# Scoring the short query tile in the first of a step's two rounds

## The chip, the cores and the metric

The program runs on one core of a Trainium2 chip. The metric is the device time of one execution in microseconds (us). Three executions of the kernel before took 2605.16 to 2609.96 us, with a median of 2608.5 us; the profiled one took 2606.21 us.

## The reference, cut to what matters

One transformer layer over x of shape (2, 2048, 256): causal attention with 16 heads of 64, rotary position coding, an ALiBi bias and a softmax, then layer norms and a gated feed-forward network. The change touches only the attention core:

```python
scores = jnp.einsum('bhqd,bhkd->bhqk', q, k) / jnp.sqrt(jnp.float32(f))
scores = scores + alibi[None]                      # rel * slope of the head * 8
scores = jnp.where(causal == 0, -1000000000.0, scores)
weights = jax.nn.softmax(scores, axis=-1)
attn = jnp.einsum('bhqk,bhkd->bhqd', weights, v)
```

The rest is q, k, v = x·w_qkv ahead of it, and attn·w_out, `_layernorm`, and the feed-forward layers behind it. All of it stays as it is.

## The kernel before

The kernel has three stages: the projection of q, k and v (to about 303 us), attention (303 to about 1825 us), and the output projection with the feed-forward network. In the attention stage the 16 heads go in 8 pairs for each of 2 batch rows, so 16 pairs; of a pair's two heads one lies on partitions 0 to 63 and one on 64 to 127. Queries go in tiles of 128. A step takes two query tiles of a pair: the "long" one (kind 0, `query_tile` 8+k, so 9+k tiles of keys) and the "short" one (kind 1, query tile 7-k, so 8-k tiles of keys), with k = 0 to 7 the step's place in the pair. Together they always have 17 tiles of keys. That makes 8 steps for a pair and 128 in all.

The keys of a query tile are cut into units of at most 512 (`score_units`): 384 and 256 at the end where a tile of 128 would be left over. A step always has 5 units. For each unit and both heads TensorE (PE in the profile) forms the scores in three passes (L968; q and k are split into a high and a low part), into one of 7 PSUM banks for each head. VectorE (DVE) adds the bias, keeps the running minimum and writes the row to SBUF (L888; the "ISA" rows of the order below, each followed by the read of its accumulator). ScalarE (ACT) takes the exponential of the whole row of one tile and head (L819). TensorE transposes the weights in groups of up to four tiles (L979), ScalarE or VectorE copies each group out of PSUM (L828, L918), and TensorE multiplies with v (L1012). The row sums are inverted (L897), spread over the columns in `inv_rows` (L901), transposed (L989), copied by ScalarE (L838), and VectorE scales the output with them (L910).

The order of the work is written out. TensorE runs, in an iteration that turns the weights of step s:

- round 0: scores of step s+1 (the units of `round_units(s+1, 0)`), products with v for step s-1 (the long tile's first 8 tiles), the turn of the long tile's first 8 tiles of step s (4 groups);
- round 1: the other units of step s+1, the other products of step s-1, the other 6 groups of step s, and at last the turn of `inv_rows` (L989).

`ENTRIES` lists these 21 uses of a bank for each iteration (10 scores, 4 + 6 groups, 1 inverse), and a use takes bank place mod 7: it waits until the use 7 places ahead of it has been read out (`ring_wait`). VectorE goes in the same order (bias of round 0, two copies, bias of round 1, the inverse, the scaling of the step before, two copies; in the steps k = 2, 5, 7 also the reduction `reduce_piece` at L924). ScalarE's order is: exponentials of the long tile (one for each head), 2 copies, exponentials of the short tile, 4 copies, the copy of the inverse. `exp` waits with a count of `biased` for the last unit of its tile.

GpSimd (POOL) prepares the next pair beside it (`make_pair`): when q and k have landed (L719 on the queue of SyncE, issued at a pair's first step behind the stores L686 that wait for L910), it makes the bias rows (L749), rounds q and k to their high parts (L774, L775), and subtracts (L781), each in two halves; L781 is two subtractions for each half.

Of the kernel before, what the change touches and what calls it, by code (L numbers as in the profile page):

```python
# [46 lines left out]
def query_tile(step, kind):  # L47

    k = step % STEPS
    return STEPS - 1 - k if kind else STEPS + k  # L50


def width(t):

    return P * (t + 1)


def score_units(t):

    units = [(k0, min(BANK, width(t) - k0)) for k0 in range(0, width(t), BANK)]  # L60
    if len(units) > 1 and units[-1][1] == P:

        k0 = units[-2][0]
        units[-2:] = [(k0, 3 * P), (k0 + 3 * P, 2 * P)]
    return units

ROUNDS = 2
STEP_UNITS = 5  # L70
CUT_UNITS = CUT_GROUPS = 2


def round_units(step, r):

    units = [(kind, c) for kind in range(2) for c in range(len(score_units(query_tile(step, kind))))]
    assert len(units) == STEP_UNITS
    return [(kind, c, STEP_UNITS * step + i) for i, (kind, c) in enumerate(units) if (i >= CUT_UNITS) == (r == 1)]


def turn_groups(t):

    return [(k, min(4, t + 1 - k)) for k in range(0, t + 1, 4)]


def round_groups(step, r):

    groups = [(step, kind, h, g) for kind in range(2) for h in range(2)
              for g in range(len(turn_groups(query_tile(step, kind))))]
    return [e for e in groups if (e[1] == 1 or e[3] >= CUT_GROUPS) == (r == 1)]  # L90
# [5 lines left out]
for _s in range(-1, ALL_STEPS):  # L96
    for _r in range(ROUNDS):
        if _s + 1 < ALL_STEPS:
            ENTRIES += [("s", u, h) for _, _, u in round_units(_s + 1, _r) for h in range(2)]
        if _s >= 0:  # L100
            ENTRIES += round_groups(_s, _r)
            if _r == ROUNDS - 1:
                ENTRIES.append(("i", _s))
# [6 lines left out]
def by_act(e):  # L110

    if e[0] == "i":
        return True
    step, kind, h, g = e
    if kind == 0 and g < CUT_GROUPS:
        return h == 1
    return round_groups(step, 1).index(e) not in (1, 3)
# [440 lines left out]
def attention(nc, ins, qk_dram, v_dram, attn_dram, slab_dram, lo_max, low, high, tables_in):  # L558
# [5 lines left out]
    with ctx:  # L564
# [60 lines left out]
        def rows_of(step, kind):  # L625

            return rows[kind][:, step % 2]

        def bank(e):

            return PLACE[e] % RING
# [23 lines left out]
        def steps(step):  # L655

            return 0 <= step < ALL_STEPS
# [147 lines left out]
        @block.scalar  # L805
        def _(act):
            act.preload_act_table(ACT.Exp)

            def exp(step, kind):
                t = query_tile(step, kind)  # L810
                if steps(step - 1):

                    act.wait_ge(inverted, step)
                units = STEP_UNITS * step + (STEP_UNITS if kind else len(score_units(t)))
                last = len(score_units(t)) - 1
                for head in range(2):
                    act.wait_ge(biased, 2 * units - 1 + head)
                    r = rows_of(step, kind)[:, head, 0:width(t)]
                    act.activation(r, r, ACT.Exp, bias=row_min[:, t, head, last:last + 1], scale=-1.0,  # L819
                                   accum_out=row_sum[:, kind, head:head + 1]).then_inc(exped, 1)  # L820

            def evacuate(step, r):
                for e in round_groups(step, r):
                    if by_act(e):
                        _, kind, head, g = e
                        k0, k = turn_groups(query_tile(step, kind))[g]
                        act.wait_ge(turned, TURN_PLACE[e] + 1)
                        act.activation(pt[kind][:, head, k0:k0 + k, :],  # L828
                                       ps[:, bank(e), 0:k * P].rearrange("p (k c) -> p k c", k=k),
                                       ACT.Copy).then_inc(out_by_act, 1)  # L830

            def copy_inverse(step):
                e = ("i", step)
                act.wait_ge(turned, TURN_PLACE[e] + 1)

                if steps(step - 1):
                    act.wait_ge(normed, step)
                act.activation(inv_wide[:], ps[:, bank(e), 0:2 * P].rearrange("p (a c) -> p a c", a=2), ACT.Copy) \  # L838
                    .then_inc(out_by_act, 1)

            for i, (lo, hi) in enumerate(FIRST_KEYS):
                act.activation(k_hi[:, 0, lo:hi], k_lo[:, 0, lo:hi].bitcast(F32), ACT.Copy)
                for qlo, qhi in FIRST_QUERIES[i]:
                    last = act.activation(q_hi[:, 0, qlo:qhi], q_lo[:, 0, qlo:qhi].bitcast(F32), ACT.Copy)
                last.then_inc(first_high, 1)
                if i == 0:
                    at = slice(S - hi, S - lo)
                    act.activation(bias[:, 0, 1, at], rel[:, at], ACT.Copy, scale=slopes[:, 1:2]).then_inc(first_bias, 1)
            for step in range(ALL_STEPS):
                exp(step, 0)  # L850
                evacuate(step, 0)
                exp(step, 1)
                evacuate(step, 1)
                copy_inverse(step)

        @block.vector
        def _(dve):
# [19 lines left out]
            def add_bias(step, r):  # L877
                for kind, c, unit in round_units(step, r):
                    t = query_tile(step, kind)
                    k0, w = score_units(t)[c]  # L880
                    off = S - width(t) + k0
                    for head in range(2):
                        if head == 0:
                            dve.wait_ge(scored, unit + 1)
                        if c:

                            dve.wait_ge(biased, 2 * unit + head - 1)
                        dve.tensor_tensor_reduce(  # L888
                            rows_of(step, kind)[:, head, k0:k0 + w], ps[:, bank(("s", unit, head)), 0:w],
                            bias[:, of_pair(step) % 2, head, off:off + w],  # L890
                            1.0, row_min[:, t, head, c - 1:c] if c else 3.0e38, ALU.add, ALU.min,
                            row_min[:, t, head, c:c + 1]).then_inc(biased, 1)
# [54 lines left out]
        def _(pe):  # L947
            def score(step, r):
                n, m = of_pair(step), of_pair(step) % 2
                for kind, c, unit in round_units(step, r):  # L950
                    t = query_tile(step, kind)
                    k0, w = score_units(t)[c]
                    if c == 0:
                        if n:
                            pe.wait_ge(pair_ready, len(FIRST_KEYS) - 1 + n)
                        else:
                            pe.wait_ge(first_ready, 2)
                            made = next(i for i, steps_made in enumerate(FIRST_STEPS) if step < steps_made)
                            if made:
                                pe.wait_ge(pair_ready, made)  # L960
                    for head in range(2):
                        ring_wait(pe, ("s", unit, head))
                    q = slice(t * P, (t + 1) * P)
                    keys = slice(k0, k0 + max(2 * P, w))
                    for i, (a, b) in enumerate(((q_hi, k_hi), (q_hi, k_lo), (q_lo, k_hi))):
                        for head in range(2):
                            part = slice(head * DH, (head + 1) * DH)
                            last = pe.matmul(ps[:, bank(("s", unit, head)), 0:max(2 * P, w)], a[part, m, q], b[part, m, keys],  # L968
                                             start=i == 0, stop=i == 2)
                    last.then_inc(scored, 1)  # L970
# [46 lines left out]
            for step in range(-1, ALL_STEPS + 1):  # L1017
                for r in range(ROUNDS):
                    if steps(step + 1):
# [643 lines left out]
```

## Time and profile before

| | before |
|---|---|
| median of 3 executions | 2608.5 us |
| profiled execution | 2606.21 us, span 2604.4 us |
| TensorE busy | 2528.3 us, 97% |
| VectorE busy | 1725.7 us, 66% |
| ScalarE busy | 1368.4 us, 53% |
| GpSimd busy | 699.0 us, 27% |
| mean granted TensorE clock | 0.993 |

How to read it: busy is the time in which an engine ran an instruction that does work. TensorE's matmuls overlap and their ends are modelled, so a short wait may lie wholly under the modelled end of the matmul before it and show as no idle time. The stretch between two places of the program, read from the start times of instructions, shows such waits too. A timeline row gives the start, the time taken, the engine, the line, the operation with its output and input, its shape, a count where several were merged, and in brackets the engine's idle time ahead of it with what ended it.

### The profile page before, as it was taken

The page shows a single profiled execution, that of the slowest core. Times are in us where ns is not written, and L with a number is a line of the kernel's source. Part 1 is how long each engine was busy: PE and PEld are TensorE (multiplying, and loading weights), DVE is VectorE, ACT ScalarE, POOL GpSimd, SP SyncE. Part 2 cuts the span into 40 slices and gives each one's busy share as a digit, 9 for nine tenths or more (in the row PEclk, how much of TensorE's full clock was granted, in tenths as well). Part 3 has the DMA queues.
Part 4 walks back from the last instruction along what each step waited for, and adds up shares of the span by engine and source line. Part 5 has one row for each costly group of instructions (what it writes and reads, how often), then busy time and mean ns, then how long its engine had stood idle before and what let it go on. Part 6 is the DMA issues. An engine that isn't in the chain of part 4 may idle for free. (4 is left out here: it accounts for less than half of the span.)

```text
span 2604.4 us, 57172 instructions
## 1 busy us (share of the span) xinstructions
PE 2528.3 (97%) x22246; PEld 2155.7 (83%) x22246; DVE 1725.7 (66%) x4485; ACT 1368.4 (53%) x2451; POOL 699.0 (27%) x488
## 2 busy tenths in 40 slices
PE   7999799999999999999999999999799999999998
PEld 5788688888888888888888888888688888888887
DVE  7888777777777777777877777777531722723613
ACT  2100266666666666666666666666343444434432
POOL 5666634224314414404413422400110000010000
PEclk9999999999999999999999999999899999999999
DMA  5667612212202212211221221221443544445434
GB/s 175 200 207 232 216 32 86 89 34 88 86 32 90 85 42 80 86 68 62 76 73 58 89 86 34 88 103 34 136 170 144 203 158 175 169 160 199 143 145 147
DMA packets 145281, 298.40 MB, mean 115 GB/s; under 512 B 22132, under 2 KB 65268, under 8 KB 137080
## 3 DMA queue, kind: packets, MB, share of 16 engines
q1 hardware_dynamic: 132440, 277.14, 30.7%
q10 hardware_dynamic: 12576, 17.58, 2.4%
q8 instruction: 185, 3.03, 0.5%
q14 instruction: 80, 0.66, 0.1%
HBM read 198.17 MB, written 96.47 MB: 113 GB/s over the span
## 5 line engine op out<-in xcount | busy, mean ns | idle before, releaser
L828 ACT ACTIVATE long_pt<-ps_ring 128x512 f32<-128x512 f32 (+1 forms) x448 | 243.1, 574 | 457.0 <-PE ps_ring L979 456.1
L888 DVE CUSTOM_DVE_ANT_0 long_rows<-ps_ring,bias,row_min 128x512 f32<-128x512 f32 (+2 forms) x640 | 398.3, 667 | 84.4 <-PE ps_ring L968 84.4
L979 PE MATMUL ps_ring<-ident,long_rows 128*128 128x128 f32 x3200 | 413.3, 278 | 6.4 <-ACT long_rows L819 6.1
L819 ACT ACTIVATE long_rows<-long_rows,row_min 128x1152 f32<-128x1152 f32 (+7 forms) x256 | 415.6, 1636 | 3.1 <-DVE row_min L888 3.1
L1012 PE MATMUL ps_v<-long_pt,v 128*64 128x128 f32 x6400 | 405.7, 277 | 0.0
L1012 PEld LDWEIGHTS ps_v<-long_pt,v 128*64 128x64 f32 x6400 | 344.1, 137 | 72.1 <-issue 63.3
L979 PEld LDWEIGHTS ps_ring<-ident,long_rows 128*128 128x128 f32 x3200 | 344.1, 140 | 59.2 <-issue 56.8
L918 DVE COPY long_pt<-ps_ring 128x512 f32<-128x512 f32 (+1 forms) x448 | 258.0, 600 | 86.4 <-PE ps_ring L979 83.6
L792 POOL CAST piece_hi<-piece 128x512 fp32r<-128x512 f32 x48 | 30.4, 633 | 943.1 <-DVE lo_max L924 485.9
L968 PE MATMUL ps_ring<-high 64*128 64x512 f32 (+2 forms) x1280 | 260.0, 401 | 18.0 <-DVE low L871 11.8
L888 DVE CUSTOM_DVE_ANT_0 long_rows<-ps_ring,bias 128x512 f32<-128x512 f32 x256 | 166.7, 689 | 144.7 <-PE ps_ring L968 144.7
L1301 ACT ACTIVATE hid<-ps_m,s_hid 128x512 f32<-128x512 f32 x128 | 88.3, 690 | 284.0 <-PE ps_m L1478 284.0
L968 PE MATMUL ps_ring<-low,high 64*128 64x512 f32 (+2 forms) x1280 | 233.4, 359 | 0.0
L968 PE MATMUL ps_ring<-high,low 64*128 64x512 f32 (+2 forms) x1280 | 233.3, 359 | 0.0
L455 DVE SCALAR_TENSOR_TENSOR prods<-ps_p,b_qk,tables 128x512 f32<-128x512 f32 x256 | 175.1, 745 | 38.4 <-PE ps_p L529 29.4
L1477 PE MATMUL ps_m<-ha_hi,high 128*128 128x512 f32 x512 | 199.5, 390 | 0.0
L1478 PE MATMUL ps_m<-ha_lo,high 128*128 128x512 f32 x512 | 199.2, 389 | 0.0
L1477 PE MATMUL ps_m<-hb_hi,high 128*128 128x512 f32 x512 | 199.2, 389 | 0.0
L1478 PE MATMUL ps_m<-low,high 128*128 128x512 f32 x512 | 199.2, 389 | 0.0
L819 ACT ACTIVATE short_rows<-short_rows,row_min 128x1024 f32<-128x1024 f32 (+7 forms) x256 | 196.1, 775 | 0.0
L749 POOL TENSOR_SCALAR bias<-rel,slopes 128x1024 f32<-128x1024 f16 (+2 forms) x64 | 176.3, 2764 | 66.1 <-DMA low<-qk_scratch 54.0
L968 PEld LDWEIGHTS ps_ring<-high 64*128 64x128 f32 x1280 | 121.7, 185 | 73.2 <-issue 48.8
(128 smaller groups left out, 4832.2 us busy)
## 6 DMA issues: line engine op xcount, KB each, us to landing
high<-slab_scratch SPq DMA_DIRECT2D x200, 512.0 KB, 4.4
low<-qk_scratch SPq DMA_DIRECT2D x32, 1024.0 KB, 7.3
qk_scratch<-turned_qk SPq DMA_DIRECT2D x256, 64.0 KB, 2.1
qk_scratch<-turned_qk ACTq DMA_DIRECT2D x256, 64.0 KB, 2.3
v_scratch<-v_rows SPq DMA_DIRECT2D x16, 1024.0 KB, 4.4
v<-v_scratch SPq DMA_DIRECT2D x16, 1024.0 KB, 6.3
attn_scratch<-o_turned SPq DMA_DIRECT2D x256, 64.0 KB, 1.6
piece<-in_slabs SPq DMA_DIRECT2D x48, 256.0 KB, 3.8
```

Of the source, the lines that this page charges most:

```text
L455: op = dve.scalar_tensor_tensor(prods[:, u % 2, 2 * half + f, :], ps[:, n % 8, :], b_qk[:, x, half, g:g + 1], tables[:, x, (f + half) % 2, ...
L749: return pool.tensor_scalar(bias[:, n % 2, head, at], rel[:, at], slopes[:, 2 * n + head:2 * n + head + 1], None, ALU.mult)
L819: act.activation(r, r, ACT.Exp, bias=row_min[:, t, head, last:last + 1], scale=-1.0, accum_out=row_sum[:, kind, head:head + 1]).then_inc(e ...
L828: act.activation(pt[kind][:, head, k0:k0 + k, :], ps[:, bank(e), 0:k * P].rearrange("p (k c) -> p k c", k=k), ACT.Copy).then_inc(out_by_ac ...
L888: dve.tensor_tensor_reduce(rows_of(step, kind)[:, head, k0:k0 + w], ps[:, bank(("s", unit, head)), 0:w], bias[:, of_pair(step) % 2, head, ...
L918: dve.tensor_copy(pt[kind][:, head, k0:k0 + k, :], ps[:, bank(e), 0:k * P].rearrange("p (k c) -> p k c", k=k)).then_inc(out_by_dve, 1)
L968: last = pe.matmul(ps[:, bank(("s", unit, head)), 0:max(2 * P, w)], a[part, m, q], b[part, m, keys], start=i == 0, stop=i == 2)
L979: last = pe.transpose(ps[:, bank(e), j * P:(j + 1) * P], rows_of(step, kind)[:, head, (k0 + j) * P:(k0 + j + 1) * P], ident[:])
L1012: last = pe.matmul(ps_v[d, kind, :], v[:, n % 2, k, d], pt[kind][:, head, k, :], start=k == 0, stop=k == t)
L1301: act.activation(hid[:, n % 2, :], ps_m[:, n % 4, :], ACT.Gelu, scale=s_hid[:, 2 + layer, m:m + 1]).then_inc(gelu_ready, 1)
L1477: pe.matmul(out, wh, hi[:, k, half_cols(half)], start=k == 0, stop=False)
L1478: last = pe.matmul(out, wh, lo[:, k, half_cols(half)], start=False, stop=k == tiles - 1 and not lo_weights)
```

## The change

The units of a step are listed short tile first and then the long one, and the first three of the five go to round 0, the last two to round 1. So round 0 holds all units of the short tile (two for k = 0 to 3, one for k = 4 to 7) and the long tile's first one or two units; round 1 holds the long tile's last two. Before, round 0 held the long tile's first two units and round 1 its other one or two and the short tile's. The counts in `exp` follow: the long tile's last unit is now the last of the step. A blank line moves every later line by one (L968 becomes L969).

```diff
 ROUNDS = 2
 STEP_UNITS = 5
-CUT_UNITS = CUT_GROUPS = 2
+CUT_UNITS, CUT_GROUPS = 3, 2
...
-    units = [(kind, c) for kind in range(2) for c in range(len(score_units(query_tile(step, kind))))]
+    units = [(kind, c) for kind in (1, 0) for c in range(len(score_units(query_tile(step, kind))))]
...
-                units = STEP_UNITS * step + (STEP_UNITS if kind else len(score_units(t)))
+                units = STEP_UNITS * step + (len(score_units(t)) if kind else STEP_UNITS)
```

On TensorE, in the iteration that turns a pair's last step (k = 7) and scores the next pair's first. Before, from the turn of the step before it:

```order
L989 MATMUL ps_ring<-ident,inv_rows 128x128 x2
L968 MATMUL ps_ring<-high 128x512 x2
L968 MATMUL ps_ring<-low,high 128x512 x2
L968 MATMUL ps_ring<-high,low 128x512 x2
L968 MATMUL ps_ring<-high 128x384 x2
L968 MATMUL ps_ring<-low,high 128x384 x2
L968 MATMUL ps_ring<-high,low 128x384 x2
L1012 MATMUL ps_v<-long_pt,v 64x128 x16
L979 MATMUL ps_ring<-ident,long_rows 128x128 x16
L968 MATMUL ps_ring<-high 128x256 x2
```

The same place now:

```order
L990 MATMUL ps_ring<-ident,inv_rows 128x128 x2
L969 MATMUL ps_ring<-high 128x512 x2
L969 MATMUL ps_ring<-low,high 128x512 x2
L969 MATMUL ps_ring<-high,low 128x512 x2
L969 MATMUL ps_ring<-high 128x512 x2
L969 MATMUL ps_ring<-low,high 128x512 x2
L969 MATMUL ps_ring<-high,low 128x512 x2
L969 MATMUL ps_ring<-high 128x512 x2
L969 MATMUL ps_ring<-low,high 128x512 x2
L969 MATMUL ps_ring<-high,low 128x512 x2
L1013 MATMUL ps_v<-long_pt,v 64x128 x16
L980 MATMUL ps_ring<-ident,long_rows 128x128 x16
```

Between the turn of the inverse and the turn of the long tile there were two units, of 512 and 384 keys, and are now three of 512.

On VectorE, in the same iteration, the twelve rows that end with the scaling of the output (`piece_lo` is a part of the weights of a later stage, reduced at L924). Before:

```order
L888 ISA row_min 128x1
L888 ISA short_rows,row_min<-ps_ring,bias 128x512
L888 ISA row_min 128x1
L888 ISA short_rows,row_min<-ps_ring,bias 128x512
L888 ISA row_min 128x1
L888 ISA short_rows,row_min<-ps_ring,bias,row_min 128x512
L888 ISA row_min 128x1
L888 ISA short_rows,row_min<-ps_ring,bias,row_min 128x512
L888 ISA row_min 128x1
L897 RECIPROCAL row_inv<-row_sum 128x4
L901 COPY inv_rows<-row_inv 128x256
L910 TENSOR_TENSOR o_turned<-ps_v,inv_wide 128x256
```

Now:

```order
L925 TENSOR_REDUCE lo_max<-piece_lo 128x1
L889 ISA long_rows,row_min<-ps_ring,bias,row_min 128x384
L889 ISA row_min 128x1
L889 ISA long_rows,row_min<-ps_ring,bias,row_min 128x384
L889 ISA row_min 128x1
L889 ISA long_rows,row_min<-ps_ring,bias,row_min 128x256
L889 ISA row_min 128x1
L889 ISA long_rows,row_min<-ps_ring,bias,row_min 128x256
L889 ISA row_min 128x1
L898 RECIPROCAL row_inv<-row_sum 128x4
L902 COPY inv_rows<-row_inv 128x256
L911 TENSOR_TENSOR o_turned<-ps_v,inv_wide 128x256
```

Two units of the short tile have gone from this piece to the round ahead of it, and the long tile's unit of 384 has come in.

## Rows read from the trace of the kernel before

**Rows 1.** The page: busy time of each engine; the bias rows (busy, mean ns).

```profile
PE 2528.3 (97%) x22246; PEld 2155.7 (83%) x22246; DVE 1725.7 (66%) x4485; ACT 1368.4 (53%) x2451; POOL 699.0 (27%) x488
...
L888 DVE CUSTOM_DVE_ANT_0 long_rows<-ps_ring,bias,row_min 128x512 f32<-128x512 f32 (+2 forms) x640 | 398.3, 667 | 84.4 <-PE ps_ring L968 84.4
```

**Rows 2.** Waits of TensorE, 300 to 1830 us: total us, times, longest.

```profile
PE ps_ring L979 <- ACT long_rows L819: 6.1, 17, 0.9
```

**Rows 3.** Windows, from one pair's last step to the next's, 14 windows.

```profile
core 0: us, PE busy (x) PEld busy (x) DVE busy (x) ACT busy (x) POOL busy (x), PEclk, DMA share, GB/s
...
1151.15:1246.41 95.26, 93.96 (x1075) 80.73 (x1074) 74.68 (x220) 64.19 (x122) 31.25 (x19) 1.00 0.21 71
...
1624.25:1718.03 93.78, 93.48 (x1074) 80.47 (x1073) 72.58 (x220) 64.03 (x121) 31.25 (x19) 1.00 0.22 72
sum 1322.80, PE 1311.97 PEld 1128.64 DVE 1033.56 ACT 897.40 POOL 436.34; mean PE 93.71 PEld 80.62 DVE 73.83 ACT 64.10 POOL 31.17
```

**Rows 4.** Windows, one for each iteration, inverse to inverse: k = 7, 4, 5, 6.

```profile
582.91:595.01 12.10, 11.81 (x136) 9.99 (x135) 9.48 (x29) 7.78 (x16) 0.00 (x0) 1.00 0.06 17
...
642.03:653.63 11.60, 11.60 (x137) 10.00 (x136) 8.35 (x27) 8.27 (x17) 0.00 (x0) 1.00 0.23 76
653.63:665.35 11.72, 11.72 (x136) 10.12 (x135) 9.21 (x28) 8.19 (x16) 1.90 (x2) 1.00 0.04 13
665.35:677.35 12.00, 11.98 (x136) 10.14 (x135) 8.65 (x27) 8.00 (x16) 0.00 (x0) 1.00 0.18 60
```

**Rows 5.** Timeline of TensorE in the iteration k = 7 from 582.91 us.

```profile
583.23 0.50 PE L968 MATMUL ps_ring<-high 64*128 64x512 f32 x2
...
584.65 1.97 PE L1012 MATMUL ps_v<-long_pt,v 128*64 128x128 f32 x32
586.55 1.09 PE L979 MATMUL ps_ring<-ident,long_rows 128*128 128x128 f32 x8
587.94 1.06 PE L979 MATMUL ps_ring<-ident,long_rows 128*128 128x128 f32 x8 [0.29 <-ACT long_rows L819]
588.93 0.38 PE L968 MATMUL ps_ring<-high 64*128 64x256 f32 x2
...
592.99 1.97 PE L979 MATMUL ps_ring<-ident,long_rows 128*128 128x128 f32 x16
```

**Rows 6.** The same iteration on ScalarE and VectorE.

```profile
585.69 2.01 ACT L819 ACTIVATE long_rows<-long_rows,row_min 128x2048 f32<-128x2048 f32 x1
...
593.25 0.29 DVE L901 COPY inv_rows<-row_inv 128x256 f32<-128x256 f32 x1
593.46 0.42 DVE L910 TENSOR_TENSOR o_turned<-ps_v,inv_wide 128x256 f32<-128x256 f32 x1
```

**Rows 7.** The load for the next pair, and the first work of GpSimd on it.

```profile
595.22 0.90 SPq L719 DMA_DIRECT2D low<-qk_scratch  x2
...
604.02 5.67 POOL L749 TENSOR_SCALAR bias<-rel,slopes 128x1024 f32<-128x1024 f16 x2 [3.02 <-DMA low<-qk_scratch]
```

**Rows 8.** Timeline in the same pair's step k = 2.

```profile
624.91 4.73 POOL L781 TENSOR_TENSOR low<-low,high 128x1024 fp32r<-128x1024 f32 x2
...
628.33 1.47 DVE L901 COPY inv_rows<-row_inv 128x256 f32<-128x256 f32 x1
...
630.74 0.50 PE L968 MATMUL ps_ring<-high 64*128 64x512 f32 x2 [0.39 <-ACT short_pt L828]
```

**Rows 9.** Step k = 0: the short tile's second exponential, and its turn.

```profile
602.50 1.15 ACT L819 ACTIVATE short_rows<-short_rows,row_min 128x1024 f32<-128x1024 f32 x1
...
604.88 1.91 PE L979 MATMUL ps_ring<-ident,short_rows 128*128 128x128 f32 x16
```

**Rows 10.** Another pair: a step's last copies by ScalarE, and the next scores.

```profile
535.31 1.53 ACT L828 ACTIVATE short_pt<-ps_ring 128x512 f32<-128x512 f32 x3 [0.27 <-PE ps_ring L979]
...
536.36 0.49 PE L968 MATMUL ps_ring<-high 64*128 64x512 f32 x2
```

**Rows 11.** The first exponential of the stage.

```profile
313.69 1.26 ACT L819 ACTIVATE long_rows<-long_rows,row_min 128x1152 f32<-128x1152 f32 x1 [3.09 <-DVE row_min L888]
```

## The prediction

> **What bounds the kernel now.** I read the page first: TensorE is busy 2528.3 of 2604.4 us [rows 1], so the end is set by TensorE's own work plus what it waits. The change adds and removes no matmul, no copy and no exponential: it moves units of scores between the two rounds of a step. So its whole worth is in TensorE's waits in the attention stage, and I looked for all of them.
>
> The list of waits shows 6.1 us for the long tile's exponentials [rows 2]. That understates them, because a wait of 0.2 us or so lies under the modelled end of the matmul before. So I cut the stage into stretches between the turns of the inverse, which come once in each iteration.
>
> An iteration with no wait takes 11.60 us (k = 4 in [rows 4]). The clock was granted in full in all of them (1.00). Three kinds stand above it at every pair: k = 5 by 0.12 us, k = 6 by 0.40, k = 7 by 0.50. Of the 0.40, 0.17 is work: the unit of 128 keys that step 7 scores is run over 256. A quiet pair takes 93.78 us [rows 3]; eight times 11.60 and that 0.17 are 92.97, and the rest, 0.81, is these three waits (0.12 + 0.22 + 0.49 = 0.83). What is left is irregular: the 14 pair periods sum to 1322.80 us, 14 quiet ones would be 1312.9, so 9.9 us more, found in ten of them, at k = 2 (and in the two longest at k = 1 too).
>
> **The cause of the regular waits.** In the iteration k = 7 the second exponential of the long tile (2048 wide) starts at 585.69 and takes 2.01, so ends at 587.70, and the second half of the turn starts at 587.94 [rows 5, 6]. The turn began at 586.55. Sixteen transposes that nothing holds take 1.97 with their modelled end (592.99), eight take 1.06 to 1.09, so eight cost 0.9 and it would have gone on at 587.45: 0.49 us of wait, the same as the window's 0.50. ScalarE starts these exponentials right behind the copy of the inverse, so their end is fixed to TensorE's turn of the inverse. Between the two TensorE has the scores of round 0 (583.23 to 584.65) and the products (1.90, to 586.55). At k = 6 and 5 the rows are 1920 and 1792 wide and the wait is smaller.
>
> **The change, part by part.** A unit of 512 keys costs TensorE 0.70 us, one of 384 keys 0.52, one of 256 or less 0.35 (1.42 us for 512 + 384 in [rows 5], with 0.19 of it at the ends: 1.23 for 896 columns).
>
> 1. Round 0 gets longer. In k = 7 it scores 512, 512, 512 in place of 512, 384: 0.87 us more between the inverse and the turn, against the 0.49 that it waits. The turn starts at 587.42 and its second half would start at 588.32, the exponential is there by 587.94: the wait is gone with 0.38 to spare. In k = 6 it scores 256, 512, 512 and in k = 5 256, 512, 512, which is 0.35 more in both, against waits of 0.22 and 0.12: gone, with 0.13 to spare in k = 6. Sum: 16 x 0.12 + 16 x 0.22 + 15 x 0.49 = 12.8 us (the last step scores nothing, so its wait stays). I take 12.4, since the copies' release adds a few hundredths; as bounds I take 9 (k = 6 and 5 keep half of their waits and k = 7 keeps 0.1) and 13.
>
> 2. Round 1 gets shorter by the same amount. What it hid: the exponentials of the short tile, and VectorE's bias ahead of the inverse. At k = 0, the worst, the second exponential of the short tile ends at 603.65 and its half of the turn starts 0.9 behind 604.88, at 605.78 [rows 9]: 2.1 us to spare, and round 1 loses 0.52 there. ScalarE's order and the start of this exponential against the turn of round 0 don't change. VectorE has four bias rows in round 1 in place of six and so comes to the inverse earlier, not later. Cost 0; if the cover were gone, each microsecond too little would cost one in each of the four steps with a wide short tile.
>
> 3. A new wait: the third unit of round 0 takes the banks of the last two groups of the step before, which ScalarE copies last. The tightest case is step 3, whose first two units are 384 and 256. In a pair without a stall the scores before began at 536.36, so the third unit would come at 536.36 + 0.87 = 537.23, and ScalarE's copies end at 535.31 + 1.53 = 536.84 [rows 10]. From the end of an instruction of ScalarE to TensorE's start went 0.24 (587.70 to 587.94), which leaves 0.15. Cost 0, at worst 16 x 0.2 = 3 us.
>
> 4. The stall at k = 2. VectorE's copy of `inv_rows`, 0.29 us elsewhere [rows 6], took 1.47 here, and ended at 629.80, while GpSimd's two subtractions ended at 629.64 [rows 8]. The copy waits for GpSimd, and TensorE waits for the copy and for the copies of groups queued behind it. So GpSimd's time sets this stall, and GpSimd's chain starts from the load that goes out behind the scaling L910 of the pair's last iteration (593.46, then the load's issue at 595.22, then 604.02) [rows 6, 7]. That scaling moves. By the durations above, after the change round 1 starts at 587.42 + 1.90 = 589.32; scores and products took 4.06 (588.93 to 592.99) and now take 0.87 less, so they end at 592.51. VectorE has its first unit of round 1 at about 589.9 and four bias rows of at most 0.67 [rows 1], less since two are of 384 and two of 256, so it is done with them between 592.0 and 592.6, and needs 0.3 to 0.5 for the inverse. I take 592.7 for the scaling, 0.75 earlier than 593.46, and the iteration ends 0.49 earlier: against TensorE's next steps the chain gains 0.27 us. A copy of `inv_rows` that comes earlier by itself gains nothing. 10 periods and twice the wait at k = 1: 12 x 0.27 = 3.2 us off. Bounds: 4 us on (the scaling does not come earlier while the iteration still shrinks by 0.49) and 9.9 off (all of it goes).
> On this the Trainium skill, in "SBUF — State Buffer", section "SBUF: two separate sides", has a rule: VectorE in a two-port mode and GpSimd take a shared pair of SBUF ports as an exclusive lock for a whole instruction. By that rule, the trace agrees (the copy ended 0.16 behind GpSimd). Were the ports shared as bandwidth instead, the copy would take perhaps twice its 0.29 and there would be no stall to move.
>
> 5. The beginning. In the first iteration no earlier step hides anything. The first exponential started at 313.69 behind the long tile's last unit [rows 11]; now that unit is the last of the five. Four more bias rows of 0.67 [rows 1] lie ahead of it, 2.7 us. But the work of VectorE up to the first inverse is the same in sum, and TensorE's next waits in that step were for VectorE. I take 0.5 us more, from 0 to 2.5.
>
> Sum: -12.4 + 0 + 0 - 3.2 + 0.5 = -15.1 us. Against the profiled 2606.2 that is 2591.1; that execution lies 2.3 below the median of the runs, so for a median 2593. The bounds: -9 + 3 + 4 + 2.5 = 0.5 on at the one end, if all went the bad way together, and -13 - 9.9 = -23 at the other.
>
> **The rivals.**
>
> - The port stall eats a part. If the scaling stays bound to VectorE and not earlier, each pair's GpSimd chain comes 0.49 us later against TensorE; ten periods pay it and some of the four quiet ones begin to, some 6 us, and the sum is -12.4 + 6 + 0.5 = -6: 2600 to 2602. For it: before, VectorE was the later of the two at 593.46. Against: it has two bias rows fewer in that round, and narrower ones.
> - The port stall vanishes. If VectorE asks for the copy while the first of GpSimd's subtractions runs, it may get in between the two, and none of the 9.9 us is left: -12.4 - 9.9 + 0.5 = -22, so 2586. Against: at 628.33 the copy came well behind the second one's start (624.91 + 2.37 = 627.28), and both move by about the same.
> - The gain is not there, within 0.2%. TensorE's stretches at k = 5 to 7 could be held by something that moves along, such as the copy of the inverse ahead of the exponentials. The wait then only moves from the turn into the scores of round 0. Against it: in [rows 5] the scores and products run without a gap.
> - Slower: the third unit of round 0 waits for ScalarE's last copy (part 3), in all steps whose first two units are narrow (k = 1, 2, 5, 6 on the side of the turning step, 64 iterations). It costs from the point at which the copy is released more than 0.39 behind its end; to undo the -15 and more than 0.2% on top it would have to come 20 us / 64 = 0.3 later than that. For it: it is the tightest margin that the change makes. Against: 0.24 is the only release time that the rows show. Price: 2612.
>
> **How the numbers follow.** Forecast (waits at k = 5 to 7 gone, port stall a little smaller) 0.68, near 2593, 2588 to 2598. Port stall eats a part, 2601: 0.10. Port stall vanishes, 2586: 0.10. No gain: 0.08. Slower: 0.04. About 0.2% (5 us) is what a measurement of this kernel can tell from no change, so the line lies at 2603. Faster gets the first three but a piece of the second: 0.86; same 0.10; slower 0.04. The range 2585 to 2601 leaves out the slower case, the case without a gain, and a piece of the rest.
>
> **What would show it.** In the changed kernel's windows between inverses, k = 5 and k = 7 come to 11.60 and k = 6 to 11.77; a quiet pair takes 93.0 in place of 93.78; the wait of L980 for the long tile's exponentials falls from 6.1 us to the last step's, under 2; the scaling of a pair's last iteration starts about 9.8 us behind the inverse ahead of it in place of 10.55; no wait of the third unit for `short_pt`. The prediction is wrong if these iterations keep their length, if an iteration k = 0 to 4 that took 11.60 grows, or if the stalls at k = 2 change by more than 0.5 us each.

## The result and the profile after

The changed kernel took 2591.15 us (median of 5 executions, 2586.21 to 2594.55), the kernel before 2608.5 in the same comparison (5 executions, 2605.16 to 2610.67). The ratio is 0.9935 with a 95% interval of 0.9919 to 0.9951, so 13 to 21 us faster, about 17. A second comparison gave 2592.42 against 2608.87, ratio 0.9942 [0.9925, 0.9958]. Forecast were 2593 and a range of 2585 to 2601.

The profiled execution took 2593.97 us, 12.2 less than that of before. The page counts the same instructions on every engine. TensorE's busy time falls by 8.1 us with the same 22246 matmuls; I read that as waits that had lain under the modelled ends of held matmuls:

```profile
span 2592.2 us, 57171 instructions
...
PE 2520.2 (97%) x22246; PEld 2157.2 (83%) x22246; DVE 1735.2 (67%) x4485; ACT 1366.8 (53%) x2451; POOL 698.3 (27%) x488
```

The list of TensorE's waits over the attention stage, to be held against [rows 2]:

```profile
PE ps_ring L969 <- DVE long_pt L919: 4.7, 13, 0.4
PE ps_ring L980 <- ACT long_rows L820: 2.1, 3, 0.9
PE ps_ring L990 <- DVE inv_rows L902: 1.5, 5, 0.4
```

The wait for the long tile's exponentials fell from 17 places to 3; two of them, with 1.7 us, lie in the last step, which scores nothing. The windows between the turns of the inverse, k = 7, 4, 5 and 6 of the same pair as in [rows 4] (columns as in [rows 3]):

```profile
581.04:592.63 11.59, 11.59 (x137) 10.12 (x135) 9.55 (x29) 7.77 (x16) 0.00 (x0) 1.00 0.07 19
...
639.24:650.85 11.61, 11.61 (x137) 10.17 (x136) 8.44 (x27) 8.26 (x17) 0.00 (x0) 1.00 0.24 77
650.85:662.43 11.58, 11.58 (x137) 10.01 (x135) 9.29 (x28) 8.20 (x16) 1.89 (x2) 1.00 0.04 13
662.43:674.17 11.74, 11.74 (x136) 10.01 (x135) 8.73 (x27) 7.98 (x16) 0.00 (x0) 1.00 0.16 58
```

12.10, 11.72 and 12.00 have become 11.59, 11.58 and 11.74: all at the floor, by which I mean the length of an iteration with no wait (11.60, and 11.77 at k = 6). And the 14 pair periods, a quiet one, the longest and the sum:

```profile
395.15:488.09 92.94, 92.94 (x1074) 80.52 (x1073) 73.00 (x220) 63.99 (x122) 31.16 (x19) 1.00 0.22 72
...
674.17:768.52 94.35, 93.38 (x1074) 80.84 (x1073) 75.40 (x220) 64.13 (x122) 31.20 (x19) 1.00 0.22 71
...
sum 1309.89, PE 1303.76 PEld 1130.31 DVE 1041.94 ACT 896.54 POOL 435.93; mean PE 93.13 PEld 80.74 DVE 74.42 ACT 64.04 POOL 31.14
```

A quiet pair takes 92.94 us in place of 93.78 [rows 3]. The sum fell by 12.9 us: 14 x 0.84 = 11.8 of it is the quiet pair, and the irregular stall at k = 2 went only from 9.9 to 8.7 (1309.89 - 14 x 92.94).

The iteration k = 7 in the order of time on TensorE, ScalarE and VectorE, to be held against [rows 5, 6]:

```profile
583.82 2.01 ACT L820 ACTIVATE long_rows<-long_rows,row_min 128x2048 f32<-128x2048 f32 x1
...
585.52 1.97 PE L980 MATMUL ps_ring<-ident,long_rows 128*128 128x128 f32 x16
587.42 0.44 PE L969 MATMUL ps_ring<-high 64*128 64x384 f32 x2
...
590.61 1.97 PE L980 MATMUL ps_ring<-ident,long_rows 128*128 128x128 f32 x16
...
590.73 0.42 DVE L911 TENSOR_TENSOR o_turned<-ps_v,inv_wide 128x256 f32<-128x256 f32 x1
```

The second exponential still starts 2.78 us behind the turn of the inverse (581.04 to 583.82, as 582.91 to 585.69 before). It ends at 585.83. The turn starts at 585.52, 0.84 later against the inverse than before, and its sixteen transposes run through as one row with no gap, where before there were two rows of eight.

Where the profiled 12.2 us lie, from the turns of the inverse in each trace: the stretch from the first to the last of them 1497.99 to 1483.81, so 14.2 less; from the stage's first score to the first inverse 15.01 in both; what comes behind the last inverse 782.3 and 784.0, and the start of the stage at 309.05 and 309.34. Those last two are outside the change. Over the eleven other traces below the one ran from 781.9 to 783.9 and the other from 306.5 to 310.4, whatever the kernel. The two profiled executions alone give a ratio of 0.9953, just outside the interval of 0.9919 to 0.9951. Part of the gap to the medians' 17 is chance: a second trace of each kernel, shown below, has 16.9 us less between the inverses where this pair has 14.2, and single executions of one kernel spread over 5 to 8 us. The rest is not placed.

### The profile page after: what moved, and what is told of

Read it like the earlier page. It is cut to its first block and busy times, and to the rows that moved or that the text cites. A ratio compares the mean times of both kernels' runs of the same rounds, so it can differ in the third digit from the quotient of the medians.

```text
span 2592.2 us, 57171 instructions
## 1 busy us (share of the span) xinstructions
PE 2520.2 (97%) x22246; PEld 2157.2 (83%) x22246; DVE 1735.2 (67%) x4485; ACT 1366.8 (53%) x2451; POOL 698.3 (27%) x488
## 5 line engine op out<-in xcount | busy, mean ns | idle before, releaser
L980 PE MATMUL ps_ring<-ident,long_rows 128*128 128x128 f32 x3200 | 406.0, 277 | 2.3 <-ACT long_rows L820 2.1
L969 PE MATMUL ps_ring<-high 64*128 64x512 f32 (+2 forms) x1280 | 260.2, 401 | 17.4 <-DVE low L872 11.8
L969 PE MATMUL ps_ring<-low,high 64*128 64x512 f32 (+2 forms) x1280 | 234.1, 359 | 0.0
L969 PE MATMUL ps_ring<-high,low 64*128 64x512 f32 (+2 forms) x1280 | 233.7, 358 | 0.0
L889 DVE CUSTOM_DVE_ANT_0 short_rows<-ps_ring,bias 128x512 f32<-128x512 f32 (+3 forms) x256 | 136.8, 571 | 130.8 <-PE ps_ring L969 130.8
L750 POOL TENSOR_SCALAR bias<-rel,slopes 128x1024 f32<-128x1024 f16 (+2 forms) x64 | 175.9, 2757 | 69.9 <-DMA low<-qk_scratch 57.8
L969 PEld LDWEIGHTS ps_ring<-high 64*128 64x128 f32 x1280 | 122.1, 185 | 72.0 <-issue 49.1
```

Of the source, the lines that this page charges most:

```text
L750: return pool.tensor_scalar(bias[:, n % 2, head, at], rel[:, at], slopes[:, 2 * n + head:2 * n + head + 1], None, ALU.mult)
L889: dve.tensor_tensor_reduce(rows_of(step, kind)[:, head, k0:k0 + w], ps[:, bank(("s", unit, head)), 0:w], bias[:, of_pair(step) % 2, head, ...
L980: last = pe.transpose(ps[:, bank(e), j * P:(j + 1) * P], rows_of(step, kind)[:, head, (k0 + j) * P:(k0 + j + 1) * P], ident[:])
```

## The experiments

Two questions were open: is it the length of round 0 that hides the exponentials, and what sets the stall at k = 2? The table gives, for each profiled execution, the time from the first to the last turn of the inverse, and how far the iterations of a kind stand above the floor (11.60, and 11.77 at k = 6) in sum over all pairs, in us. It is worked out from the start times of the turns of the inverse, which are given to 0.01 us, so the sums are good to about 0.1. The stall belongs to k = 2, and part of it shows in the iteration after it.

| kernel | first to last inverse | k = 5 | k = 6 | k = 7 | k = 2 and 3 | ratio to before, 95% |
|---|---|---|---|---|---|---|
| before | 1497.99 | 1.9 | 3.3 | 7.5 | 10.2 | 1 |
| before, again | 1499.09 | 1.6 | 3.4 | 7.5 | 11.3 | |
| changed | 1483.81 | -0.3 | -0.4 | -0.2 | 9.4 | 0.9935 [0.9919, 0.9951] |
| changed, again | 1482.15 | -0.3 | -0.4 | -0.2 | 7.8 | 0.9942 [0.9925, 0.9958] |
| order alone | 1510.56 | 7.1 | 8.7 | 4.8 | 13.3 | 1.0035 [1.0022, 1.0047] |
| cut alone | 1480.48 | -0.2 | -0.2 | 2.0 | 4.3 | 0.9915 [0.9899, 0.9932] |
| four units | 1485.57 | -0.3 | -0.5 | 4.1 | 5.9 | 0.9963 [0.9950, 0.9975] |
| before, split | 1487.39 | 1.6 | 3.4 | 7.5 | 0.0 | 0.9938 [0.9922, 0.9955] |
| changed, split | 1474.13 | -0.3 | -0.4 | -0.2 | -0.2 | 0.9902 [0.9885, 0.9918] |
| cut, split | 1476.13 | -0.2 | -0.2 | 2.0 | -0.1 | 0.9909 [0.9892, 0.9925] |
| before, direct inverse | 1518.57 | 4.3 | 4.4 | 7.4 | 11.5 | 1.0077 [1.0061, 1.0094] |
| changed, direct inverse | 1485.98 | -0.3 | 0.9 | 4.3 | 5.9 | 0.9947 [0.9930, 0.9963] |
| changed, load first | 1487.13 | -0.3 | -0.4 | -0.2 | 11.4 | one execution |

### The two halves of the change apart

The short tile first, but two units in round 0:

```diff
-CUT_UNITS, CUT_GROUPS = 3, 2
+CUT_UNITS, CUT_GROUPS = 2, 2
```

> The short tile's units come first, but the cut stays at two units. Theory (the gain is the length of round 0, which hides the long tile's exponentials): round 0 scores 1024 columns at k = 7 (+0.17 us against before) but 768 at k = 5 and 6 (-0.35). Waits: k = 7 0.49 - 0.17 = 0.32, k = 6 0.22 + 0.35 = 0.57, k = 5 0.12 + 0.35 = 0.47, so 1.36 a pair in place of 0.83: 8 us slower than before, 2616 us; windows between inverses: k = 5 near 12.05, k = 6 near 12.3, k = 7 near 11.9. Rival (the gain comes of the order, the long tile's last units being the last): most of the 17 us gain is here too, 2592 to 2598.

Measured: 2618.7 us against 2610.06. Windows k = 7, 5 and 6 of one pair:

```profile
585.70:597.62 11.92, 11.86 (x137) 10.26 (x136) 9.91 (x30) 7.78 (x16) 0.00 (x0) 1.00 0.04 13
...
657.25:669.29 12.04, 11.78 (x137) 9.98 (x135) 9.02 (x28) 8.21 (x16) 1.90 (x2) 1.00 0.04 12
669.29:681.62 12.33, 11.97 (x137) 10.01 (x136) 8.52 (x28) 7.99 (x16) 0.00 (x0) 1.00 0.16 55
```

11.92, 12.04 and 12.33 where 11.9, 12.05 and 12.3 were expected. The order by itself makes it slower. The time between the inverses grew by 12.6 us: 8 of them at k = 5 to 7, as forecast, by the length that round 0 loses at k = 5 and 6 and gains at k = 7; 3 at k = 2 and 3; and 1.6 at k = 1 and 4, which I did not take apart. The rival, that the order brings the gain, has fallen.

The long tile first, three units in round 0 (made from the kernel before):

```diff
-CUT_UNITS = CUT_GROUPS = 2
+CUT_UNITS, CUT_GROUPS = 3, 2
```

> The long tile stays first, three units in round 0. Theory: round 0 grows by 0.35 us at k = 7 and by 0.70 at k = 5 and 6, so the waits at k = 5 and 6 go and 0.14 stays at k = 7: -12.4 + 2 = -10, 2598 us; windows k = 5 at 11.60, k = 6 at 11.77, k = 7 at 11.74. Rival (order): no gain, 2608.

Measured: 2587.16 against 2610.06, 11 us faster than I expected and, by the point values, 4 to 5 faster than the whole change (the two intervals overlap). Windows k = 7, 5 and 6 of one pair:

```profile
577.49:589.23 11.74, 11.74 (x137) 10.13 (x136) 9.49 (x29) 7.78 (x16) 0.00 (x0) 1.00 0.05 13
...
647.23:658.81 11.58, 11.58 (x136) 10.12 (x135) 9.30 (x28) 8.20 (x16) 1.90 (x2) 1.00 0.05 13
658.81:670.57 11.76, 11.76 (x136) 10.16 (x135) 8.65 (x27) 7.99 (x16) 0.00 (x0) 1.00 0.17 58
```

k = 5 and 6 came to the floor and k = 7 to 11.74, as expected. What was not expected is the stall at k = 2: 4.3 us in place of 10. That is 6 of the 11 us; the other 5 are not placed. The copies of `inv_rows` tell why the stall shrank. In one pair GpSimd's two subtractions and the copy are:

```profile
806.53 4.77 POOL L781 TENSOR_TENSOR low<-low,high 128x1024 fp32r<-128x1024 f32 x2
808.69 0.38 DVE L901 COPY inv_rows<-row_inv 128x256 f32<-128x256 f32 x1
```

The first subtraction ends about 2.4 behind 806.53, at 808.9, and the copy ended at 809.07 while the second was still to run: it got in between the two. In a later pair of the same trace the copy asks 0.02 us after the first subtraction has ended (at 995.20), when the second is at work, and waits for all of it:

```profile
992.80 4.72 POOL L781 TENSOR_TENSOR low<-low,high 128x1024 fp32r<-128x1024 f32 x2
995.22 2.45 DVE L901 COPY inv_rows<-row_inv 128x256 f32<-128x256 f32 x1
```

With this cut VectorE has only narrow units (384 and 256 keys) left in round 1 at k = 2, comes to the copy 0.46 us earlier against the pair's beginning than in the changed kernel (44.22 and 44.68 behind the inverse that opens it), and so asks in six of the pairs while the first subtraction runs. Five of these copies take 0.35 to 0.38 us; the sixth asks 1.26 us ahead of the first subtraction's end (1277.60), takes 1.41, and gets in before the second all the same:

```profile
1275.24 4.75 POOL L781 TENSOR_TENSOR low<-low,high 128x1024 fp32r<-128x1024 f32 x2
1276.34 1.41 DVE L901 COPY inv_rows<-row_inv 128x256 f32<-128x256 f32 x1
```

In the changed kernel's trace every copy at k = 2 asks while the second runs. That is the rival of the prediction in which the stall vanishes; it had a chance of 0.10.

### What holds the copy of `inv_rows`

First try: no copy at all. The reciprocal writes the spread rows itself.

```diff
-                dve.reciprocal(row_inv[:], row_sum[:]).then_inc(inverted, 1)
...
-                dve.tensor_copy(inv_rows[:].rearrange("p k (h d) -> p k h d", h=2),
-                                row_inv[:].rearrange("p k (h a) -> p k h a", a=1).to_broadcast([P, 2, 2, DH])) \
-                    .then_inc(inv_spread, 1)
+                dve.reciprocal(inv_rows[:].rearrange("p k (h d) -> p k h d", h=2),
+                               row_sum[:].rearrange("p k (h a) -> p k h a", a=1).to_broadcast([P, 2, 2, DH])) \
+                    .then_inc(inverted, 1)
```

> The kernel before, but VectorE's reciprocal writes the spread inv_rows itself (256 columns from a broadcast input) and there is no copy of inv_rows. Theory (the irregular stall at k = 2 is that copy waiting for GpSimd's subtraction): the reciprocal doesn't wait for GpSimd, the k = 2 stall goes, the waits at k = 5 to 7 stay: about 10 us faster than before, 2598 us, pair periods all near 93.8. Rival 1 (the reciprocal waits for GpSimd just the same): no change, 2608. Rival 2 (the stall at k = 2 is VectorE having too much to do there, the copy only the place where it shows): the saved instruction gives 0.2 us of the 0.8 at k = 2, 3 us in all.

> The changed kernel with the same edit of the inverse. If the two kinds of wait are independent, it is 10 us faster than the changed kernel, 2581 us, 27 below before; pair periods near 93.0 and no iteration above 11.62 but k = 6 (11.75). If the change had already taken the port stall away, it gives nothing: 2591.

Measured: 2629.46 (before with the edit) and 2595.84 (changed with the edit), against 2610.06. The first was 19 us slower than without the edit, which neither theory nor rival had. The second is 3 to 5 us slower than the changed kernel by the medians, but its ratio of 0.9947 [0.9930, 0.9963] overlaps; between the inverses it took 1485.98 us, 2 to 4 more. The instruction itself is the reason, here with GpSimd at work beside it and with GpSimd idle:

```profile
610.80 1.75 DVE L899 RECIPROCAL inv_rows<-row_sum 128x256 f32<-128x256 f32 x1
...
682.62 1.75 DVE L899 RECIPROCAL inv_rows<-row_sum 128x256 f32<-128x256 f32 x1
```

A reciprocal of 256 columns takes 1.75 us, where that of 4 columns took 0.17 and the copy 0.29. It does not wait for GpSimd: the 30 of them in the kernel before that ran beside a subtraction took 1.75 too. But it is 1.3 us more ahead of the turn of the inverse in every step. The iterations k = 2 and 3 kept 11.5 and 5.9 us above the floor, but with an instruction of this length on the path this pair of runs does not tell what held them. It does say that the changed kernel has more room there: 1.3 us more on VectorE in 128 steps cost it 2 to 4 us between the inverses and the kernel before 20 (1518.57).

Second try: cut GpSimd's subtractions, so that each holds for a quarter of the time.

```diff
-                        last = pool.tensor_tensor(b[:, m, cols], b[:, m, cols].bitcast(F32),
-                                                  a[:, m, cols].bitcast(F32), ALU.subtract)
+                        for at in range(cols.start, cols.stop, S // 8):
+                            part = slice(at, at + S // 8)
+                            last = pool.tensor_tensor(b[:, m, part], b[:, m, part].bitcast(F32),
+                                                      a[:, m, part].bitcast(F32), ALU.subtract)
```

> The changed kernel with each of GpSimd's subtractions of the next pair (1024 columns, 2.36 us) cut into four of 256 columns. Theory (VectorE's copy of inv_rows waits for the end of the GpSimd instruction that runs, and gets in between two of them): the copy takes at most about 0.9 us, TensorE no longer waits at k = 2, the 9.4 us above the floor in the windows k = 2 and 3 fall to about 1, 8 us faster than the changed kernel. Rival (the copy waits until GpSimd has nothing queued): the copy still takes 1.5 to 2 us and nothing changes.

> Long tile first with three units in round 0, and the subtractions cut in four. Theory: windows k = 2 and 3 at 11.60, k = 7 at 11.73 as without the split: 4 us faster than the cut alone (which had 4.3 us left there), about 2583 against 2610 before.

> The kernel before with GpSimd's subtractions cut in four, and nothing else. Theory (two independent waits): the windows k = 2 and 3 come to the floor, those of k = 5 to 7 keep 1.9, 3.3 and 7.5 us, so 10 us faster than before, 2599; against the changed kernel with the split (26 us faster than before) the change of rounds alone is then worth 13 to 16 us. Rival (the split helps only together with the change): 2609.

Measured: 2582.85 (changed, split) and 2584.43 (cut, split) against 2608.87; 2594.55 (before, split) against 2609.41. In a step k = 2 of the changed kernel with the split:

```profile
715.55 5.64 POOL L784 TENSOR_TENSOR low<-low,high 128x256 fp32r<-128x256 f32 x8
717.01 0.80 DVE L904 COPY inv_rows<-row_inv 128x256 f32<-128x256 f32 x1
```

The copy comes while eight subtractions run back to back, waits for the one at work and gets its turn: 0.80 in place of up to 2.12. No copy of the steps k = 1 and 2 took over 0.90 in the three kernels with the split. GpSimd pays 0.9 us for it (5.64 for eight, 4.72 for two), which nothing waits for. The pair periods, the changed kernel with the split (one of 14, and the sum) and the kernel before with the split:

```profile
672.34:765.28 92.94, 92.94 (x1074) 80.51 (x1073) 73.01 (x220) 64.04 (x122) 32.94 (x31) 1.00 0.22 72
...
sum 1301.25, PE 1301.25 PEld 1127.37 DVE 1024.00 ACT 896.74 POOL 460.57; mean PE 92.95 PEld 80.53 DVE 73.14 ACT 64.05 POOL 32.90
```

```profile
675.92:769.73 93.81, 93.50 (x1075) 80.56 (x1073) 73.19 (x220) 64.01 (x122) 32.85 (x31) 1.00 0.22 72
...
sum 1313.30, PE 1308.98 PEld 1127.72 DVE 1019.75 ACT 896.16 POOL 459.92; mean PE 93.50 PEld 80.55 DVE 72.84 ACT 64.01 POOL 32.85
```

All 14 periods of the one are 92.94 or 92.95, all of the other 93.80 or 93.81. This is the cleanest measurement of the change that I have: 12.05 us over 14 pairs, 0.86 for each, with the stall taken out of both. The two kinds of wait are independent, and 9.5 and 8.6 us of stall stood on top (1322.80 - 1313.30, 1309.89 - 1301.25). The rival, a copy that waits until GpSimd has nothing queued, has fallen, and so has the one that VectorE simply had too much to do at k = 2: with the same work on VectorE the stall is gone. The kernel before gained 10.6 us between the inverses by the split, as expected; its median fell by 15, 4 more than the trace accounts for. The changed kernel with the split has the lowest median of all, 26 us below before. The cut with the split lies inside its interval, but between the inverses the changed kernel is 2.0 us shorter, all of it at k = 7: that is what the order adds once the cut is made and the stall is out of the way.

### What sets the time of GpSimd's chain

The load of the next pair's q and k ahead of that of the small piece:

```diff
                     if k == 0:
-                        load_piece(n, 0)
...
                                     .then_inc(raw_loaded, 16)
+                            load_piece(n, 0)
```

> The changed kernel, with the load of the next pair's q and k issued ahead of the load of the small piece in the same queue, 0.47 us earlier. Theory (the time at which GpSimd's chain starts sets the stall at k = 2): the windows k = 2 and 3, 9.4 and 7.8 us above the floor in two executions, come to 3 to 5. Rival: no change there, 8 to 9.

Measured in one execution: 2598.03 us, and 11.4 us at k = 2 and 3 in place of 9.4 and 7.8; the step k = 1 stood 1.8 above the floor in place of 0.4. The edit did the opposite of what I wanted:

```profile
596.69 0.91 SPq L720 DMA_DIRECT2D low<-qk_scratch  x2
597.63 0.43 SPq L669 DMA_DIRECT2D piece<-in_slabs  x1
```

```profile
604.87 0.62 POOL L794 CAST piece_hi<-piece 128x512 fp32r<-128x512 f32 x1 [33.94 <-DMA piece<-in_slabs]
605.57 1.27 POOL L796 TENSOR_TENSOR piece_lo<-piece,piece_hi 128x512 fp32r<-128x512 f32 x1
606.82 5.71 POOL L751 TENSOR_SCALAR bias<-rel,slopes 128x1024 f32<-128x1024 f16 x2
```

GpSimd's program works on the piece first and on the pair's load second. The piece (256 KB) now lands behind the two loads of 1 MB, so the bias rows started 10.75 us behind the issue of the load in the mean, 8.75 and 8.64 in the two traces of the changed kernel. Less the 0.47 of the earlier issue, the chain started 1.5 us later and the stall grew. That supports the rule that the chain's start sets the stall, from the other side; this edit did not bring an earlier start, so it does not show the saving by one. The stall grew less than the delay alone would have it, because in eight of the 15 pairs the copy of k = 2 now asked while the first subtraction ran and got in before the second (1.14 to 1.85 us each, against 2.10 to 2.12 in the other seven).

### How short round 1 may get

Made from the cut alone:

```diff
-CUT_UNITS, CUT_GROUPS = 3, 2
+CUT_UNITS, CUT_GROUPS = 4, 2
```

> Long tile first, four units in round 0 and one in round 1, for where a shorter round 1 begins to cost. By TensorE's cover the k = 7 wait of 0.13 goes too. VectorE then has eight bias rows of up to 0.67 ahead of its two copies: it is done with them some 0.3 to 0.7 us after the first group is turned, which TensorE needs only in round 1, so no wait of it: 2 us faster than the cut alone but for the port stall, 2585. Rival (VectorE becomes late for the turn's banks): 0.3 us or more in each of 128 steps, 2620 and above.

Measured: 2598.15 against 2608.87: faster than before, slower than the cut alone by 5 us between the inverses of the profiled executions (1485.57, 1480.48), and not the 2585 expected. The stage's waits are small and in several places. At k = 7, where 2 us more are lost, the row is:

```profile
584.74 0.69 DVE L888 CUSTOM_DVE_ANT_0 long_rows<-ps_ring,bias 128x512 f32<-128x512 f32 x1
...
584.97 0.49 PE L968 MATMUL ps_ring<-high 64*128 64x512 f32 x2
```

The fourth unit's second head takes the bank that the first unit's first head held, and the program waits for both heads' banks before it starts a unit; VectorE had read it by 584.74, and the unit starts 0.23 behind that. With seven banks, four units for two heads are one too many. I had looked at the banks of the turn only. This wait is about 0.17 us, since the unit could have started at 584.80 (a pass of 256 columns takes 0.12 here). I did not take apart the rest of the 5 us.

### Once more, for what is chance

> The changed kernel once more, to see what differs from one execution to another. If the time from the issue of the next pair's load to GpSimd's first work on it (mean 8.75 us after, 8.44 before) is chance, the mean comes out elsewhere between 8.4 and 8.8 and the windows k = 2 and 3 have 6 to 11 us above the floor; if the change lengthens the load, it is 8.75 again. The windows k = 5 to 7 are the same in any case.

> The kernel before once more, for the time from the issue of the next pair's load to GpSimd's first work (8.44 us mean in its one trace, 8.64 to 8.75 in the two of the changed kernel). If the difference is chance it comes out between 8.5 and 8.75 here, and the windows k = 2 and 3 hold 10 to 14 us above the floor in place of 10.2; if the change lengthens the load, 8.44 again and 10. The windows k = 5 to 7 hold 1.9, 3.3 and 7.5 us again.

Measured: 2592.42 us (changed), windows k = 5 to 7 the same to 0.1 us in sum, k = 2 and 3 at 7.8; the kernel before, in one execution, 2606.31 us, 1.6, 3.4 and 7.5 at k = 5 to 7, and 11.3 at k = 2 and 3. The time from the load's issue to GpSimd's first work on it was 8.64 (changed, again) and 8.59 (before, again), after 8.75 and 8.44. So the 0.3 us by which it differed between the first two traces is not the change's. The stall was 10.2 and 11.3 before, 9.4 and 7.8 after: 2 us less in the mean of two, with a spread nearly as large.

The spread has an order. Take the time from the inverse that ends the iteration k = 7 to GpSimd's first work on the next pair (L749, L750 after), in the mean of 14 pairs; it says how late GpSimd's chain runs against TensorE's next steps. With the stall at k = 2 and 3 beside it:

| kernel | start of the chain | stall, k = 2 and 3 |
|---|---|---|
| changed, again | 8.86 | 7.8 |
| changed | 9.00 | 9.4 |
| before | 9.00 | 10.2 |
| before, again | 9.20 | 11.3 |

The stall follows the start of the chain, within each kernel too, as long as the copy asks while the second subtraction runs, as it does at k = 2 in all four. Two traces of each kernel are few, but this is the saving by an earlier start that the load's edit was to show.

## Why the prediction was right, step by step

- **The reading that a quiet pair holds 0.81 us of hidden waits at k = 5, 6 and 7** was right, and it was the main term. The stretch between inverses fell by 14.2 us where 15.6 (12.4 and 3.2) was put; k = 5 to 7 gave 12.7 + 0.9 = 13.6 of it, a little more than the 12.4, since these iterations came 0.02 below the floor of 11.60. The second pair of traces has 16.9 (1499.09 to 1482.15), 13.2 of it at k = 5 to 7.
- **Part 1**, the turn at k = 7 starting 0.87 later against the inverse: 585.52 - 581.04 = 4.48, against 3.64 before, so 0.84. At k = 6 the spare 0.13 was enough. That it is the length of round 0 is shown by the order alone and the cut alone, which hit their windows to 0.03 us.
- **Part 2**, nothing lost in round 1: right, k = 0, 1 and 4 are at the floor. The run with four units shows that this ends one unit further.
- **Part 3**, the third unit's new wait: none. With the split, which takes the stall out, the iterations k = 2 of the changed kernel are 11.60. The one wait for `short_pt` in the changed trace (0.39 us) stands behind the stall of one pair, as the one of [rows 8] does. The slower rival did not come.
- **Part 4** was right in its mechanism and off in its size. The scaling ran 9.69 us behind the inverse ahead of it (590.73 - 581.04) where 9.8 was forecast, and 10.55 before; the copy still waited for GpSimd. But the 3.2 us to be gained came as 1.2 (9.9 to 8.7) in the first pair of traces and 2 in the mean of two. The term mis-sized is the gain of 0.27 us for each stalled pair. Against TensorE the chain gained nothing in the first pair of traces (9.00 and 9.00 us behind the inverse) and 0.34 in the second (9.20 and 8.86), 0.17 in the mean: the scaling did come 0.86 earlier while the iteration shrank by 0.51, but the load's own time was 0.3 us longer in the first changed trace (8.75 and 8.44), and it varies by more than that from pair to pair (7.64 to 9.88 us in one trace, but for the first pair's 4.64). The two rivals on this stall had 0.10 each. Neither came in the changed kernel, but a copy that slips between two subtractions is real: the cut alone lives on it.
- **Part 5**, 0.5 us at the beginning: it is 0.0 (15.01 from the first score to the first inverse in both; the second trace of the kernel before has 15.98, so a difference of 0.5 would not have stood out).
- The forecast 2593 against 2591.15 is then partly luck: the terms that came out too large or too small (parts 1, 4 and 5) are each off by 0.5 to 2 us, and the executions of one kernel spread over 8 us.

## What to carry to other kernels

Where the engine at the bound shows almost no idle time, cut the stage at an instruction that comes once in each iteration and compare the lengths of the stretches: 0.1 to 0.5 us a step was hidden under modelled ends and made 0.5% of the time. When units move between two rounds, count what each round must hide (here the exponentials of the widest rows) against its length; the cut did this. The order alone cost time, and on top of the cut it was worth 2 us. And a short copy on VectorE that sits on the path is worth looking up in the trace beside GpSimd's long instructions: cutting those brought another 9 us for four lines.

## What the runs showed of the hardware

- A VectorE copy from SBUF to SBUF (256 fp32 columns, 0.29 us) took up to 2.12 us in the changed kernel and 2.46 in the cut alone, and ended 0.15 us behind the GpSimd subtraction that was at work when it asked. Its turn comes between two GpSimd instructions that follow each other at once: in all 23 cases of a copy that asked during the first of two subtractions (seven in the cut alone, 16 in the changed kernel with the load first) it ended 0.15 to 0.18 us behind the first one's end, with the second still to run. It took at most 0.90 with subtractions of 256 columns (k = 1 and 2). The exclusive lock for a whole instruction that the Trainium skill states ("SBUF — State Buffer", section "SBUF: two separate sides") agrees with all of these.
- VectorE's reciprocal took 0.17 us for 4 columns and 1.75 for 256, some 6.3 ns for each further column, beside or without GpSimd.
- Eight subtractions of 256 columns took GpSimd 5.64 us, two of 1024 columns 4.72.
